# A fourth set of expert weights in the ring, splits two experts ahead and in two halves, and weight loads issued in front of the result additions

**Trace summary.** The page is one execution under the profiler, slowest core; times in us unless marked ns, Lnnn a source line. Parts: engine busy times, 40 slices in busy tenths (PEclk is TensorE's granted clock), DMA queues, the critical chain, the costliest instruction groups (busy, mean ns, idle before and its releaser), DMA issues.

```text
span 749.0 us, 12303 instructions
## 1 busy us (share of the span) xinstructions
PE 558.6 (75%) x2886; PEld 395.6 (53%) x2902; DVE 408.5 (55%) x843; ACT 272.6 (36%) x501; POOL 227.6 (30%) x335
## 2 busy tenths in 40 slices
PE   3778898988658968687865624499998697679940
PEld 2555555655326646445643413277776575567730
DVE  4464776677434887857698383344343443343316
ACT  3244345334232454523244100335453453344313
POOL 0022333123220333320256344124443233233412
PEclk9776999999875798979998766589999898989985
DMA  6020010000003300240111238646875566546566
GB/s 232 9 58 17 17 29 16 16 17 16 17 0 114 112 15 15 99 154 1 56 61 78 102 139 306 231 113 133 200 187 116 178 126 191 170 84 101 107 141 248
DMA packets 32084, 75.28 MB, mean 101 GB/s; under 512 B 5428, under 2 KB 7094, under 8 KB 30390
## 3 DMA queue, kind: packets, MB, share of 16 engines
q0 software_dynamic: 9760, 37.75, 20.0%
q1 hardware_dynamic: 22294, 37.17, 15.1%
HBM read 44.22 MB, written 30.43 MB: 100 GB/s over the span
## 4 chain that ended last, share of the span: by engine, by line
PE 51%; DVE 13%; DMA 9%; issue 9%; ACT 5%; POOL 5%; SPq 4%; POOLq 2%; ACTq 1%; DVEq 0%
PE pair L459 8%; PE pair L461 6%; PE pair L460 6%; DMA w_raw<-in_experts 5%; PE qkv_ps L459 2%; PE pair L849 2%; PE pair L535 2%; PE pair L497 2%; SPq L418 2%; PE out_a L459 2%; DMA qT<-maxT 2%; PE qkv_ps L460 2%; PE qkv_ps L461 2%; ACT probs L1452 2%; PE out_a L460 1%
## 5 line engine op out<-in xcount | busy, mean ns | idle before, releaser
L1800 POOL DMA_INDIRECT sums<-y_sb,slot_rows x38 | 60.1, 1583 | 105.2 <-ACT y_sb L1648 97.6
L459 PE MATMUL pair<-w_lo,xsT_hi 128*128 (+1 forms) x160 | 73.1, 457 | 11.3 <-DVE w_lo L1291 9.2
L460 PE MATMUL pair<-w_hi,xsT_lo 128*128 (+1 forms) x160 | 68.6, 429 | 0.0
L461 PE MATMUL pair<-w_hi,xsT_hi 128*128 (+1 forms) x160 | 68.4, 427 | 0.0
L1291 DVE TENSOR_TENSOR w_lo<-w_raw,w_hi (+1 forms) x72 | 45.5, 687 | 38.3 <-ACT w_hi L1583 37.5
L1695 POOL TENSOR_SCALAR_AFFINE_SELECT probs<-probs 128x1024 f32<-128x1024 f32 x32 | 36.0, 1126 | 96.7 <-ACT probs L1452 96.7
L1721 POOL TENSOR_TENSOR xprob<-xprob,xrec 128x512 f32<-128x512 f32 x32 | 33.3, 1048 | 91.2 <-DVE xrec L1094 91.2
L959 DVE TENSOR_REDUCE neg_max<-pair 128x8 f32<-128x1024 f32 x32 | 39.1, 1223 | 30.9 <-PE pair L513 30.9
L1362 DVE TENSOR_TENSOR z<-silu_g,pair 128x256 f32<-128x256 f32 x39 | 16.4, 420 | 66.4 <-ACT silu_g L1635 66.4
L1583 ACT CAST w_hi<-w_raw (+1 forms) x72 | 40.0, 621 | 33.5 <-DMA w_raw<-in_experts 31.2
L459 PEld LDWEIGHTS pair<-w_lo,xsT_hi 128*128 128x128 f32 x160 | 33.2, 207 | 25.6 <-issue 19.1
(11 more groups left out here) (317 smaller groups left out, 1353.8 us busy)
## 6 DMA issues: line engine op xcount, KB each, us to landing
w_raw<-in_experts POOLq DMA_DIRECT2D x11, 1536.0 KB, 6.9
xs_in<-dispatched SPq DMA_DIRECT2D x41, 272.0 KB, 3.3
dispatched<-blank SPq DMA_DIRECT2D x17, 272.0 KB, 3.0
x<-sums SPq DMA_DIRECT2D x16, 256.0 KB, 5.8
sums<-blank SPq DMA_DIRECT2D x10, 256.0 KB, 3.2
xT<-in_xT SPq DMA_DIRECT2D x8, 256.0 KB, 2.8
x_in<-in_x SPq DMA_DIRECT2D x8, 256.0 KB, 2.7
ctxT<-in_ctxT SPq DMA_DIRECT2D x8, 256.0 KB, 2.7
```

What stands on the lines that cost most here:

```text
L459: pe.matmul(out, stat_hi, mov_lo, start=start, stop=False)
L460: pe.matmul(out, stat_lo, mov_hi, start=False, stop=False)
L461: return pe.matmul(out, stat_hi, mov_hi, start=False, stop=stop)
L1800: pool.indirect_dma_start(acc_dram[q], bass.IndirectOffsetOnAxis(ap=slot_rows[q][:, 0:1], axis=0), y_sb[q][:], None, compute_op=ALU.add).t ...
```

**Old kernel.**

| | us |
|---|---|
| median of 3 runs | 752.25 (752.18 to 752.72) |
| the profiled execution | 750.58 |
| its span, first to last instruction | 749.0 |
| PE matmul busy | 558.6 (75%) |
| DVE busy | 408.5 (55%) |
| ACT busy | 272.6 (36%) |
| POOL busy | 227.6 (30%) |
| slots, first silu to last silu | 482.10 to 715.19 |

**Computes.**

```python
x = hidden_states.reshape(-1, orig_shape[-1])            # 1024 tokens x 512
scores = jax.nn.sigmoid(x @ gate_w.T) + bias             # 16 experts
topk_w, topk_idx = jax.lax.top_k(scores, TOPK)           # 4 of them for each token
topk_w = topk_w / (jnp.sum(topk_w, axis=-1, keepdims=True) + 1e-20)
cw = jnp.sum(jax.nn.one_hot(topk_idx, E, dtype=x.dtype) * topk_w[..., None], axis=1)
g = jnp.einsum('th,eih->eti', x, Wg)                     # 256 hidden features
u = jnp.einsum('th,eih->eti', x, Wu)
z = jax.nn.silu(g) * u
out = jnp.einsum('eti,ehi->th', z * cw.T[:, :, None], Wd)
out = out + jax.nn.silu(x @ Sg.T) * (x @ Su.T) @ Sd.T    # a shared expert
```

**Modification.**

- `SETS` is 4. Set 2 of `w_hi` and of `w_lo` now lies over buffers of the routing (`x2T_hi`, `x2T_lo`, `logitT`, the rank and place tables), which are dead once the slots begin. The shared expert uses set 3.
- In the steps of expert k the engines split expert k+2, no longer k+1: three chunks in its first step, three in its second, all six in one step where the expert has one slot. The splits stand at the end of the step, behind `slot_z_high` and `slot_z_low`. Expert 1 is split ahead of the first slot.
- POOL asks for expert k+3 in the first step of expert k, in front of `add_results(t-1)`, after waiting for the previous weight load and for `slot_done` t (slot t-1 finished, whose set is reused). Expert 2 is loaded as soon as the tables are there and the shared gate and up products are done.
- The table is made with 16 more small DVE instructions: its column 8 has the word for the loads (expert, set, order), its column 9 the word for the second half of the splits. One small constant load (`ring`) is gone.

```diff
-SETS = 3
+SETS = 4
-EARLY, LATE = range(WCH - 4), range(WCH - 4, WCH)
+EARLY, LATE = range(WCH // 2), range(WCH // 2, WCH)
@@ DVE
-                    split_low(buf, w_hi_ready, w_lo_ready, (k + 1) * WCH, chunks)
-
+                    split_low(buf, w_hi_ready, w_lo_ready, (k + 2) * WCH, chunks)
+
+            split_low(1, w_hi_ready, w_lo_ready, WCH)
             slot_x_low(0, 0)
 
             def step(t, q):
-                word = dve.value_load(tab[0:1, 3, bass.ds(t, 1)], min_val=0, max_val=4 * NE)
-                next_expert_low(t, word, EARLY)
+                early = dve.value_load(tab[0:1, 3, bass.ds(t, 1)], min_val=0, max_val=4 * NE)
+                late = dve.value_load(tab[0:1, 9, bass.ds(t, 1)], min_val=0, max_val=4 * NE)
                 slot_z(t, q)
                 slot_x_low(t + 1, 1 - q)
-                next_expert_low(t, word, LATE)
                 slot_z_low(t)
+                next_expert_low(t, early, EARLY)
+                next_expert_low(t, late, LATE)
@@ ACT
+            act.wait_ge(w_in, 48)
+            split_high(1, w_hi_ready)
             act.wait_ge(tables_ready, 1)
...
-                    act.wait_ge(w_in, k * 16 + 48)
+                    act.wait_ge(w_in, k * 16 + 64)
@@ POOL
             pool.wait_ge(tables_ready, 1)
-            pool.wait_ge(sh_down_done, B)
-            pool.wait_ge(xs_turned, 1)
-            load_expert(2, 2)
+            pool.wait_ge(sh_up_done, 2 * FC)
+            pool.wait_ge(w_in, 48)
+            load_expert(pool.value_load(tab[0:1, 7, 2:3], min_val=0, max_val=NE - 1), 2)
...
                 with pool.If(word > 0):
...
+                    if isinstance(t, int) and t == 0:
+                        pool.wait_ge(sh_down_done, B)
+                    else:
+                        pool.wait_ge(slot_done, t)
+                    k, buf, e = word % NE, ((word >> 4) % 4).with_bounds(min_val=0, max_val=SETS - 1), (word >> 6).with_bounds(min_val=0, max_val=NE - 1)
+                    pool.wait_ge(w_in, k * 16 + 16)
+                    load_expert(e, buf)
...
             def step(t, q):
                 slot_meta(t + 2, q)
+                load_later_expert(t)
                 if not isinstance(t, int) or t > 0:
                     add_results(t - 1, 1 - q)
-                    load_later_expert(t)
```

More of the change, by code:

```diff
@@ L190, in program @@
         gate_in = sb("gate_in", [128, KC, NE]); gate_hi = sb("gate_hi", [128, KC, NE], F32R); gate_lo = sb("gate_lo", [128, KC, NE], F32R)
-        logitT = sb("logitT", [NE, HB * 128])
-        w_hi = sb("w_hi", [128, SETS, WCH, D], F32R)
-        w_raw = under("w_raw", [128, SETS, WCH, D])
-        w_lo = sb("w_lo", [128, SETS, WCH, D], F32R)
+        w_hi = under("w_hi", [128, SETS, WCH, D], F32R)
+        sb("w_hi_sets01", [128, 2, WCH, D], F32R)
+        x2T_hi = sb("x2T_hi", [128, KC, HB, 128], F32R); logitT = sb("logitT", [NE, HB * 128])
+        upto_mask = sb("upto_mask", [128, NE, NE]); prod = sb("prod", [128, NE, NE])
+        sb("w_hi_set3", [128, WCH, D], F32R)
+        w_lo = under("w_lo", [128, SETS, WCH, D], F32R)
+        w_raw = under("w_raw", [128, SETS, WCH, D])
+        sb("w_lo_sets01", [128, 2, WCH, D], F32R)
+        x2T_lo = sb("x2T_lo", [128, KC, HB, 128], F32R); picked_place = sb("picked_place", [128, TOPK, B, NE])
+        tri = sb("tri", [128, 128]); tri_bf = sb("tri_bf", [128, 128], BF16); ones_bf = sb("ones_bf", [128, 128], BF16)
+        rank = sb("rank", [128, B, NE]); place = sb("place", [128, B, NE])
+        sb("w_lo_set3", [128, WCH, D], F32R)
         count = sb("count", [128, NE]); thresholds = sb("thresholds", [128, 8]); over = sb("over", [128, NE, 8])
         n_slots = sb("n_slots", [128, NE]); slots_to = sb("slots_to", [128, NE])
-        upto_mask = sb("upto_mask", [128, NE, NE]); prod = sb("prod", [128, NE, NE])
         slot_no = sb("slot_no", [128, 1]); rounds = sb("rounds", [128, len(range(SETS, NE, SETS))])
@@ L1272, in slot_tables @@
                 total(work[:, 0:1])
-                link(dve.tensor_scalar(column(7), work[:, 0:1], float(NE - 1), None, ALU.min))
-                dve.tensor_scalar(column(8), work[:, 0:1], float(NE), None, ALU.is_lt).then_inc(columns_ready, 1)
+                dve.tensor_scalar(column(7), work[:, 0:1], float(NE - 1), None, ALU.min).then_inc(columns_ready, 1)
                 dve.wait_ge(columns_turned, 1)
@@ L1659, in step @@
             def step(t, q):
-                word = act.value_load(tab[0:1, 3, bass.ds(t, 1)], min_val=0, max_val=4 * NE)
-                next_expert_high(t, word, EARLY)
+                early = act.value_load(tab[0:1, 3, bass.ds(t, 1)], min_val=0, max_val=4 * NE)
+                late = act.value_load(tab[0:1, 9, bass.ds(t, 1)], min_val=0, max_val=4 * NE)
                 slot_silu(t, q)
                 slot_x_high(t + 1, 1 - q)
-                next_expert_high(t, word, LATE)
                 if not isinstance(t, int) or t > 0:
@@ L1667, in step @@
                 slot_z_high(t)
+                next_expert_high(t, early, EARLY)
+                next_expert_high(t, late, LATE)
             slot_steps(act, step, 3)
@@ L1803, in load_later_expert @@
             def load_later_expert(t):
-                word = pool.value_load(tab[0:1, 3, bass.ds(t, 1)], min_val=0, max_val=4 * NE)
+                word = pool.value_load(tab[0:1, 8, bass.ds(t, 1)], min_val=0, max_val=4 * NE * NE)
                 with pool.If(word > 0):
[L1807 to L1810, removed]
-                        buf = pool.value_load(ring[0:1, bass.ds(k, 1)], min_val=0, max_val=SETS - 1)
-                        load_expert(k, buf)
-                    pool.sem_inc(held)
+                    if isinstance(t, int) and t == 0:
[5 more added lines that the diff above has]
+                    load_expert(e, buf)
             slot_meta(0, 0)
```

45 lines of the change are left out of this document (28 added, 17 removed).

**Effect.** The edit saved 2.8% of the run time.

| | before | after |
|---|---|---|
| median of 4 runs each | 752.21 (748.06 to 752.72) | **731.84** (728.7 to 735.12) |
| ratio | | **0.9719**, 95% interval 0.9671 to 0.9767 |
| the profiled execution, its span | 750.58, 749.0 | 728.7, 727.0 |
| slots, first silu to last silu | 233.1 | 209.0 |
| excess over 38 steps of 5.07 us | 40.4 | **16.3** |

What follows compares the result with a forecast made beforehand. The prediction took the slot loop as PE-bound except for 40.4 us of late expert weights; 3.6 + 4.4 + 1.1 + 0.6 + 1.5 = 11.2 put back left 29.2 gained: 750.58 to 721.4, as median 723; range 715 to 736.

Steps and rivals of the forecast that it cites:

- the three places named: Excess in the slot loop: 5.3 us between slots 0 and 1, 13.5 between 16 and 18, 21.2 between 23 and 28.
- its own band of 717 to 731: The times counted as the forecast of 723 us itself coming true, given a chance of 0.72.
- a half split ... I take 0.3: 12 x 0.3 = 3.6 us.: Twelve loop steps with three chunks split: DVE is late for z and x_low, 0.3 us each, 3.6 in all.
- the bound of 0.8: Upper bound per half split: DVE's 0.6 us and a bit of each step's second word and second branch.
- the splits hide altogether: Rival: in the loop half splits cost 0 and full ones 1.5 us; 36 gained, 716; chance 0.08 (below 717).
- The full splits: Steps 16 and 24, six chunks in one step: 2.2 us each, 4.4 in all; bounds 1.5 to 2.5 each.
- the rival on the clock: Full splits idle PE, the clock falls again, 2.2 us more per step: 735; chance 0.12, shared with loads staying close.
- a clock of 0.5 inside the loop: Sign against the prediction: it is wrong if the granted clock falls to 0.5 inside the slot loop.
- Slots 0 and 1: Loop start: slot 1's gate-up begins 2.9 us sooner, expert 2's full split delays slot 2; 1.1 us put back.
- Close loads: Steps 17 and 25: ACT waits for a weight load asked for one step earlier; 0.3 us each, 0.6 in all.
- Ahead of the loop: Before the slots: expert 2's load beside the last padding DMAs delays slot 0's rows by 1.5 us, 0 to 3.5.
- additions behind loads, slower: Rival: additions follow weight loads on POOL; if eight loop loads each add 7.0 us, 56 more, 779; chance 0.04.

**Why the prediction was right and wrong.**

**The bound and the sign: right.** The 40.4 us of excess were late weights, in the three places named, and they are gone with the clock loss that came behind them. PE no longer waits for `w_lo`, ticks without splits are 4.95 to 5.22, and no load stands in the chain. The time is inside the range and 9 us above the forecast, just past its own band of 717 to 731. Of the 9 some 7.4 are terms of the sum, as below. The other 1.5 are spread: the median lay 3.1 above the profiled execution, and the forecast had added 1.7.

**The step that failed: "a half split ... I take 0.3: 12 x 0.3 = 3.6 us."** It measured 0.68, 8.1 us in all. The mechanism, DVE late for z, was right, and the size rested on the earlier trace rows, where z follows the splits at once. There the step's word had been read ahead of the early splits. In the changed kernel both reads of the next step stand between the splits and z, as the order of the code shows, and leave DVE idle for 0.60 to 1.52 us. I had counted "a bit of the second word" in the bound of 0.8 and not in the value. With the reads moved on DVE alone that idle time is 0, and the 12 half splits cost 1.0 and 2.4 us in the two executions, part of it waits for additions. That is near the 0 which the rival "the splits hide altogether" gave for half splits. So the third chunk itself, for which the forecast had its 3.6, costs next to nothing.

**The full splits.** Step 16 measured 2.57 against 2.2 + 0.3: right in size, and in part by luck. ACT's six casts put silu 17 0.8 late (tick 5.89), and 0.98 us of the rest are the reads ahead of z, for which the forecast had nothing. Step 24 measured 4.52, 2.0 more, and there the clock fell, as the rival on the clock had it, at one of its places. Four stretches of the changed kernel, around steps 16 and 24:

```profile
576.00:580.00 4.00, 1.58 (x8) 0.84 (x7) 2.57 (x5) 1.51 (x3) 1.15 (x3) 1.00 1.02 329
...
622.00:626.00 4.00, 1.24 (x6) 0.61 (x5) 2.33 (x5) 1.35 (x3) 2.66 (x5) 1.00 0.95 293
626.00:628.00 2.00, 2.00 (x7) 1.51 (x6) 0.87 (x3) 1.66 (x3) 0.00 (x0) 0.50 1.08 224
628.00:630.00 2.00, 2.00 (x8) 1.53 (x6) 1.11 (x2) 0.00 (x0) 0.97 (x3) 0.65 0.22 39
```

The granted clock is 0.50, the 1.2 GHz level, after a stretch with PE busy for 1.24 of 4 us. After 1.58 of 4 us it stayed at 1.00. Matmuls at that level are part of why tick 25 took 8.76 us, where tick 17 took 6.82. The second execution of the changed kernel did the same (0.50, 8.63 us). The rule of HAM oscillation on the Trainium skill's page TensorE: Matmul & The Clock Gate, that waits between matmuls bring the cold clock back, is borne out at this one place and not at step 16. The prediction named a clock of 0.5 inside the loop as a sign against it, and that sign came, for at most 2 of the 9 us. With DVE's reads late z is there sooner, and the clock stayed at 1.00 at this place in both executions. This is the second, where tick 25 still took 7.31:

```profile
614.00:616.00 2.00, 1.04 (x5) 0.52 (x3) 2.00 (x5) 1.68 (x4) 1.81 (x4) 1.00 1.12 399
616.00:618.00 2.00, 1.62 (x7) 1.21 (x8) 0.87 (x2) 0.37 (x1) 1.27 (x1) 1.00 0.90 242
```

**Slots 0 and 1: right** (1.15 and 0.1, against 1.1). **Close loads: right in size for the changed kernel** (ACT waited 0.75 and 0.65 us), though partly because the late z hid them: without it ACT's waits are 2.20 and 2.83, and step 16 costs 2.42 with them, hardly less than with the reads.

**Ahead of the loop: right in size.** The first silu came 1.6 us later, against 1.5. The cause is the one named: the last padding DMA took 5.65 us to land, and 2.83 before. But the reason given for taking 1.5 of 3.5, that only the load's first part meets the padding, was not so. The load left at 459.65 and landed 9.7 us later, at 469.3, and the last padding DMA left at 466.87. So it is the load's end that met it. After the last silu there are 34.3 us in place of 33.8, a term the sum did not have.

**The sum redone:** 721.4 + 4.5 (half splits) + 2.1 (full splits, with the 0.6 for close loads taken off) + 0.2 (slots 0 and 1) + 0.1 (ahead of the loop) + 0.5 (behind it) = 728.8, against 728.7 measured.

**The credit was given to the wrong part.** The prediction put the gain down to the fourth set. The runs put 17 us down to the load in front of the addition alone, in the kernel of three sets, and, with that order, show no gain of the fourth set until the splits leave their place ahead of silu and z. The sum could not show this, since it took the parts together. Three sets with the splits at the end of the step were not tried.

**The rival "additions behind loads, slower"** is ruled out as a loss, and the opposite is shown: with the load behind the addition the same kernel is slower by 10 us. In the changed kernel ACT waits 2.4 us for additions in all the slots, and it waited 2.3 before. The path that the rival named is real, though: it is the wait that shows with DVE's reads late, 8.2 to 11.3 us on ACT. An addition behind a load was issued over 2.03 us in place of some 1.6:

```profile
572.55 0.59 POOL L1773 DMA_DIRECT2D w_raw<-in_experts  x1 [2.53 <-issue]
...
574.15 2.03 POOL L1821 DMA_INDIRECT sums<-y_sb,slot_rows  x1 [0.82 <-POOL slot_rows L1817]
```

**What to carry to other kernels.**

When work moves in an in-order engine, write down for the new place what the engine's queue does between it and the next urgent instruction, the reads of registers above all. Here two reads of words cost 8 to 10 us of loop. Moving them to where the engine waits anyway made the changed kernel 0.9622 and 0.9561 of the time before (0.9551 to 0.9693 and 0.9517 to 0.9606) instead of 0.972. Ask for a late load ahead of everything that itself waits, and try that before spending memory on another buffer. Keep what waits for a load out from in front of work that does not need it.

**What the runs showed of the hardware.**

- A read of a register from `tab`, placed behind queued DVE work, lies bare. In the changed kernel, behind two reads and with z's other inputs ready, DVE was idle ahead of z for 0.81 to 0.85 us within one pass of the loop, 0.98 to 1.52 us over its branch, and 0.60 us once on the way into it. Where nothing was read it started at once, over the branch too.
- With a 1.5 MB load beside the padding DMAs the last of them took 5.65 us to land (3.83 to 6.37 in the other runs with that load), 2.83 before, and 2.60 with the load out of the way. The section on queues, rings and completion order of the Trainium skill's page DMA: Bandwidth & Descriptors says that each DMA engine takes turns between the queues that have work. The trace does not contradict this, and does not show it either: when the last padding DMA left, 2.5 us of the load were still to come, so 5.65 us would also fit a wait for the load's end. What it does show is that the engines had no time to spare: the mean busy share of the 16 was 0.96 to 1.05 in each stretch of 2 us from 460 to 470 us, and 0.40 and 0.45 from 462 to 466 with the load late.
- With the addition first, a load's median landing was 9.9 us, against 7.3 in the changed kernel. And an addition right behind a load took 9.3 us to land, against a median of 4.8. So the second of the two lands late in both orders. The cause stays open.
